# One list of attention steps, cell by cell, with all keys on chip

**Trace summary.** One profiled execution on the slowest core, in us unless ns is written; L12 is line 12 of the kernel. 1 busy time (PEld: TensorE's weight loads), 2 busy tenths in 40 slices (PEclk: granted clock), 3 DMA queues, 4 the chain that ended last, 5 costly groups with the idle time before them and its releaser, 6 DMA issues. The chain is left out here.

```text
span 3159.4 us, 51808 instructions
## 1 busy us (share of the span) xinstructions
PE 2721.5 (86%) x18352; PEld 1309.7 (41%) x18352; DVE 2066.2 (65%) x4525; ACT 1344.9 (43%) x2598; POOL 236.5 (7%) x709
## 2 busy tenths in 40 slices
PE   7698989999999986999999998685689899788885
PEld 4244434345655652433333333433243444344334
DVE  5686766505455448987979893864766656666737
ACT  2175755541111111876768778101133333334441
POOL 0113132210000000000000000000010100101000
PEclk9597987659999995998989999886686957868888
DMA  7303030000000043003030000068311512411100
GB/s 238 51 2 42 2 42 2 2 18 1 1 1 14 1 138 49 2 2 41 2 42 2 2 2 1 14 190 205 83 45 41 92 32 50 81 34 49 36 28 27
DMA packets 73853, 134.67 MB, mean 43 GB/s; under 512 B 11384, under 2 KB 31096, under 8 KB 70008
## 3 DMA queue, kind: packets, MB, share of 16 engines
q1 hardware_dynamic: 73592, 131.34, 18.8%
HBM read 89.88 MB, written 40.37 MB: 41 GB/s over the span
## 5 line engine op out<-in xcount | busy, mean ns | idle before, releaser
L1100 ACT ACTIVATE PF<-PS 128x512 f32<-128x512 f32 (+3 forms) x2368 | 1220.3, 561 | 1094.1 <-PE PS L942 494.9
L1325 DVE TENSOR_REDUCE MP<-PS 128x2 f32<-128x1024 f32 x704 | 846.1, 1224 | 192.0 <-PE PS L899 183.9
L973 PE MATMUL PS<-PF,VG 128*32 128x256 f32 (+3 forms) x9728 | 812.1, 418 | 31.3 <-DVE OS L1349 29.1
L899 PE MATMUL PS<-KFR,QFR 48*128 48x512 f32 (+3 forms) x2304 | 630.3, 554 | 127.7 <-DVE MP L1313 45.8
L942 PE MATMUL PS<-QFR,KFR 50*128 50x512 f32 (+3 forms) x2304 | 546.9, 471 | 105.4 <-ACT PF L1100 101.8
L899 PEld LDWEIGHTS PS<-KFR,QFR 48*128 48x128 f32 x2304 | 246.4, 216 | 608.2 <-issue 315.8
L973 PEld LDWEIGHTS PS<-PF,VG 128*32 128x32 f32 x9728 | 211.1, 116 | 387.8 <-issue 163.1
L942 PEld LDWEIGHTS PS<-QFR,KFR 50*128 50x128 f32 x2304 | 249.4, 213 | 274.6 <-ACT PF L1100 238.9
L1313 DVE CUSTOM_DVE_ANT_0 JUNK<-PS,WC 128x512 bf16<-128x512 f32 (+3 forms) x384 | 207.3, 577 | 147.7 <-PE PS L899 109.3
L772 PE MATMUL PS<-WAR 128*128 128x512 f32 (+3 forms) x880 | 270.2, 440 | 16.8 <-DVE HT L1252 16.2
L706 POOL TENSOR_SCALAR_AFFINE_SELECT PF<-PF 128x128 f32<-128x128 f32 x512 | 146.2, 292 | 1254.0 <-ACT PF L1100 1246.4
(11 more groups left out here) (123 smaller groups left out, 1675.1 us busy)
## 6 DMA issues: line engine op xcount, KB each, us to landing
MASKS<-rope_scores SPq DMA_DIRECT2D x56, 256.0 KB, 3.1
WC<-rope_scores SPq DMA_DIRECT2D x56, 256.0 KB, 3.1
rope_scores<-HT SPq DMA_DIRECT2D x28, 256.0 KB, 2.4
QFR<-parts_a_q SPq DMA_DIRECT2D x18, 256.0 KB, 12.9
KFR<-parts_a_k SPq DMA_DIRECT2D x18, 256.0 KB, 14.6
QFR<-parts_b_q SPq DMA_DIRECT2D x18, 256.0 KB, 12.8
KFR<-parts_b_k SPq DMA_DIRECT2D x18, 256.0 KB, 14.5
QFR<-parts_c_q SPq DMA_DIRECT2D x18, 256.0 KB, 13.3
```

Of the source, the lines that this page charges most:

```text
L899: ins = mm(bank(slot + h, w), QS[rows, o + tb * P:o + (tb + 1) * P], KS[rows, o + s0:o + s0 + w], start=True, stop=True)
L973: ins = mm(PS[32 * j:32 * j + 2 * DH, 7 * CH + t0:7 * CH + t1], V, PT[:, u % SETS, j, t0:t1], start=first and step[2] == 0, stop=last, til ...
L1100: sc.activation(PT[:, u % SETS, j, off:CH], bank(4 + n % RING2, CH - off), ACT.Exp).then_inc(L.exp_done, 1)
L1325: ins = v.reduce_max(dst, src, AX.X)
```

**Starting point.**

- median time of 3 runs: 3243.49 us
- the profiled execution's own time: 3161.12 us
- its span: 3159.4 us
- mean granted TensorE clock: 0.836
- busy: PE / DVE / ACT / POOL: 2721.5 / 2066.2 / 1344.9 / 236.5 us

**Task.**

```python
# A: causal, but the masked scores are zeroed, not removed: they keep a weight in the softmax
scores = jnp.einsum('bthd,bshd->bhts', q, k)
scores = scores * jnp.tril(jnp.ones((T, T)))
attn = softmax(scores / T ** 0.5); out = attn @ v
# B: no mask; two score products, weighted by 1 and -lambda
score = softmax(attn1 - lam * attn2); out = score @ v
# C: causal with -inf, and a rope score that all heads share
ac = jnp.einsum('bhtd,bhsd->bhts', q, k)
ar = jnp.einsum('btd,bsd->bts', qr, kr)
attn = softmax(where(mask, -inf, (ac + ar[:, None]) / scale)); out = attn @ v
```

**Patch.** The order of the work becomes cells: for each chunk of 512 queries the four groups in turn, in one list of steps without a break from the first cell to the last. All keys of an attention stay on chip; queries come by cell into a ring of three. The max steps of a cell are spread over the score steps of the cell before it. In A the units "e" and "m" go; one step a cell ("suf") multiplies a triangle of ones with the values and adds sums of later values (made on GpSimd), and VectorE weights the result with exp(-max) and adds it when the output is turned. In C the stage "ar" and its way through DRAM go: the rope scores are made in "ar" steps inside the list and kept on chip, and every score unit gets its rope by the two matmuls per head. The save of the pv bank moves from VectorE to ScalarE, and the value stack takes 17 columns a head in place of 32.

```diff
+CELL = "mspmsp"
+CELL_FIRST = "msmspp"
+LEAD = 3
+MTR_DUE, SUF_DUE, OTR_DUE = 1.6, 0.25, 3.5
...
+        self.cells = [(c, g) for c in range(NC) for g in range(NG)]
+        self.units, self.first, self.last = [], [], []
+        for n, (c, g) in enumerate(self.cells):
+            self.first.append(len(self.units))
             for sb in range(BPC * (c + 1) if causal else NB):
+                self.units.append((n, sb, max(0, sb - BPC * c) * P if causal else 0))
+            self.last.append(len(self.units) - 1)
...
-            if zeros:
-                self.units += [("e", c, None, 0), ("m", c, None, 0)]
...
-        self.added = {full[len(full) * (2 * n + 1) // (2 * KEPT)]: n for n in range(KEPT)} if rope else {}
...
+        due = []
+        for n, (c, g) in enumerate(self.cells):
+            end = self.first[n] - LEAD
+            begin = self.first[n - 1] - LEAD if n else end
+            steps = []
+            if self.rope and g == 0:
+                steps += [("ar", tb, i) for tb in range(BPC * c, BPC * (c + 1)) for i in range(c + 1)]
+            steps += [("max", x) for x in self.cell_jobs[n]]
+            due += [(begin + (end - begin) * (x + 1) / len(steps), step) for x, step in enumerate(steps)]
+            due.append((end, ("neg", n)))
+            due.append((self.first[n] - MTR_DUE, ("mtr", n)))
+            if self.zeros:
+                due.append((self.last[n] - SUF_DUE, ("suf", n)))
+            due.append((self.last[n] + OTR_DUE, ("otr", n)))
+        due = [step for _, step in sorted(due, key=lambda x: x[0])], [at for at, _ in sorted(due, key=lambda x: x[0])]
+        self.steps, at = [], 0
         for u in range(self.n_unit + LAG):
+            k = u - LAG
+            order = CELL_FIRST if k > 0 and k in self.first else CELL
+            seen = {"m": 0, "s": 0, "p": 0}
+            for token in order:
                 if token == "m":
+                    while at < len(due[0]) and due[1][at] <= u + seen["m"] / order.count("m"):
+                        self.steps.append(due[0][at])
+                        at += 1
+                if token == "s" and u < self.n_unit:
+                    self.steps.append(("score", u, seen["s"]))
+                if token == "p" and k >= 0:
+                    self.steps.append(("pv", k, seen["p"]))
+                seen[token] += 1
+        self.steps += due[0][at:]
+        self.ring = {}
+        for step in self.steps:
+            if step[0] in ("ar", "max", "mtr", "suf", "otr"):
+                self.ring[step] = len(self.ring) + 1
...
+                for n in range(len(L.cells)):
+                    max_rows(L, n)
+                    if L.causal and n in (0, 2, 4):
+                        load_k(L, 1, n // 2 + 1)
+                    if n > 0 and n + 2 < len(L.cells):
+                        sp.wait_ge(L.score_ready, HG * (L.last[n - 1] + 1))
+                        settled("sp", sp)
+                        load_q(L, n + 2)
...
-                   ("", wave("o1", "hyp", "p2") + each("ar")), ("C", None), ("", wave("o2", "hypout"))]
+                   ("", wave("o1", "hyp", "p2")), ("C", None), ("", wave("o2", "hypout"))]
...
+                    if step[0] == "ar":
+                        _, tb, i = step
+                        if i == 0 and tb % BPC == 0:
+                            pe.wait_ge(L.rope_in, (tb // BPC + 1) * ROPE_DMAS)
+                        w = min(CH, (tb + 1) * P - i * CH)
+                        rope_product(bank(slot, w), ROPE_Q, tb * P, P, ROPE_K, i * CH, w).then_inc(L.slot_ready, 1)
...
+                    if step[0] == "suf":
+                        c, g = L.cells[step[1]]
+                        if g == 0:
+                            pe.wait_ge(L.suffix_ready, BPC * (NC - 1) + (BPC - 1) * (c + 1))
+                        f = slice(g * HG * VW, (g + 1) * HG * VW)
+                        for i in range(BPC):
+                            b = BPC * c + i
+                            dst = bank(slot, HG * VW, i * HG * VW)
+                            ins = mm(dst, LATER[:], VX[:, b * HV + f.start:b * HV + f.stop], start=True, stop=b == NB - 1)
+                            if b < NB - 1:
+                                ins = mm(dst, ONE[:], FB[:, i, f] if i < BPC - 1 else FE[:, c, f], start=False, stop=True)
+                        ins.then_inc(L.slot_ready, 1)
...
-                        rope = L.rope and u not in L.added
...
-                        if rope:
+                        if L.rope:
                             for h in range(2):
-                                rope_product(bank(4 + (n + h) % RING2, CH - off), ROPE_K, sb_ * P, P, ROPE_Q, c * CH + off, CH - off,
+                                rope_product(bank(4 + (e + h) % RING2, CH - off), ROPE_K, sb_ * P, P, ROPE_Q, c * CH + off, CH - off,
                                              start=False).then_inc(L.score_ready, 1)
...
+                        size = (CH - off) // HALVES
+                        t0 = off + half * size
+                        for j in range(HG):
+                            v0 = (sb_ * H + g * HG + j) * VW
+                            ins = mm(PS[32 * j:32 * j + 2 * DH, 7 * CH + t0:7 * CH + t0 + size], VX[:, v0:v0 + 2 * DH],
+                                     PT[:, u % SETS, j, t0:t0 + size], start=first and half == 0, stop=last, tile_position=(0, 32 * j),
+                                     skip_group_check=True)
...
+                        if L.zeros and u == L.first[n] and r == 0:
+                            act.wait_ge(L.neg_ready, n + 1)
+                            sc.activation(EM[:, n % 2], MX[:, n % 2], ACT.Exp, scale=-1.0).then_inc(L.weight_done, 1)
+                    if step[0] == "pv" and step[2] == HALVES - 1 and step[1] in L.last:
+                        n = L.last.index(step[1])
+                        act.wait_ge(L.pv_done, step[1] + 1)
+                        if n > 0:
+                            act.wait_ge(L.slot_ready, L.ring["otr", n - 1])
+                        sc.copy(OS[:], bank(7)).then_inc(L.out_saved, 1)
...
-                    if step[0] == "score" and step[1] in L.added:
-                        _, u, r = step
-                        for j in (2 * r, 2 * r + 1):
-                            e = L.exp_no[u] + j
-                            dve.wait_ge(L.score_ready, group * L.n_exp + e + 1)
-                            b = bank(4 + e % RING2)
-                            v.tensor_tensor(b, b, ARK[L.added[u]], ALU.add).then_inc(L.rope_added, 1)
...
+                        w = min(CH, (tb + 1) * P - i * CH)
+                        if (i + 1) * CH >= (tb + 1) * P:
+                            ins = v.tensor_tensor(AR[at][:, 0:w], bank(slot, w), MASK[:, CH - w:CH], ALU.add)
+                        else:
+                            ins = v.tensor_copy(AR[at][:, 0:w], bank(slot, w))
...
+                        weight = EM[:, n % 2].rearrange("p j b -> p b j").unsqueeze(3).to_broadcast([P, BPC, HG, VW])
+                        v.tensor_tensor(SUF, src, weight, ALU.mult).then_inc(L.slot_free, 1)
...
+                        if L.zeros:
+                            dve.wait_ge(L.slot_free, L.ring["suf", step[1]])
+                            clink(v.tensor_tensor(RES, src[:, :, :, 0:VW], SUF, ALU.add))
+                            src = RES
```

More of the change, by code:

```diff
@@ L41 @@
 NG = H // HG
-MW = 1024
 PARTS = 2
@@ L89, in __init__ @@
[L89 to L99, removed]
@@ new lines, in __init__ @@
+            self.last.append(len(self.units) - 1)
+        self.n_unit = len(self.units)
+        masked = [u for u in range(self.n_unit) if self.diagonal(u)]
+        self.mask_no = {u: HG * i for i, u in enumerate(masked)}
+        self.jobs, self.cell_jobs = [], []
+        for n, (c, g) in enumerate(self.cells):
+            begin = len(self.jobs)
+            for tb in range(BPC * c, BPC * (c + 1)):
+                end = (tb + 1) * P if causal else T
+                for i, s0 in enumerate(range(0, end, CH)):
+                    w = min(CH, end - s0)
+                    self.jobs += [(n, r, tb, i, s0, w, causal and s0 + w == end) for r in range(PAIRS)]
+            self.cell_jobs.append(range(begin, len(self.jobs)))
@@ L115, in __init__ @@
+        self.plan()
         s = lambda x: sem(f"{name}_{x}")
-        self.stack_in = s("stack_in")
+        self.k_in = [[s(f"k_in{h}{c}") for c in range(NC)] for h in range(2)]
+        self.q_in = [s(f"q_in{i}") for i in range(QRING)]
         self.max_rows_in = s("max_rows_in")
@@ L132, in diagonal, with rope_tile @@
     def diagonal(self, u):
-        kind, c, sb, off = self.units[u]
-        return self.causal and kind == "s" and sb >= BPC * c
+        n, sb, off = self.units[u]
+        return self.causal and sb >= BPC * self.cells[n][0]
+    def rope_tile(self, tb, i):
+        return (tb % BPC) * (tb // BPC + 1) + i
     def plan(self):
[L139 to L156, removed]
+        due = []
+        for n, (c, g) in enumerate(self.cells):
```

(192 more changed lines are left out.)

407 lines of the change are left out of this document (130 added, 277 removed).

**Predicted.** All three attentions were taken as bound by TensorE. A minus 100 us, B nothing, C with its stage minus 150 to 200 make about minus 290: 2950 us, range 2790 to 3090.

**Effect.** The edit saved 8.2% of the run time.

The kernel after takes 2936.45 us (median of 4 runs, 2930.62 to 2944.26), the kernel before 3227.84 us (median of 4, 3187.76 to 3250.5): a ratio of 0.9178, with a 95% interval of 0.9106 to 0.925.

The account below looks back on a forecast made before the run.

Parts of the forecast that it names:

- C gains 60 to 100 us inside: Inside C, without the stage: 720 to 760 us in place of about 820, so minus 60 to 100.
- The wait for exp: In C: TensorE loses 75.6 us of waiting for exp, which came late behind VectorE's additions.
- nothing in the change sets the clock directly: The clock as open point: C ran at 0.64 in one stretch though TensorE was busy 142.9 of 158 us.
- the added matmuls: In C: TensorE gains 512 full-width rope matmuls at 0.315 us, 160 us.
- the yardstick: B's pace for A and C: 16 cells of 16 units in 696 us, 2.72 us a unit, at clock 0.94.
- The stage that makes the rope scores ahead of C: Loss of the "ar" stage, whose end has TensorE busy 11 of 40 us, DMA 97% busy: minus 80 to 100 us.
- B gains nothing: In B: work stays as it is apart from a copy moved to ScalarE, so no gain.
- A gains 100 us: In A: 480 us in place of some 580, with 370 us for 136 full-width units by B's pace: minus 100.
- The products that make the sums of the zeroed scores: In A: the new "suf" products cost an estimated 25 us.
- this item: In A: "e" and "m" go (19.4 us scores, 27.6 half of pv, other half alike, 14.2 waiting); "suf" costs 25.

**Why the prediction was right in the sum and wrong in three of its parts.**

The forecast was 2950 us, the measured time 2936.45. That the sum came out so near is in good part luck, because errors went opposite ways. By the two traces A lost 18 us where 100 were forecast as won, B won 66 where nothing was forecast, C with the stage ahead of it won 156 (150 to 200 forecast), the start won 22, and the part between A and B lost 4. That makes 222 us, not the 290 of the forecast; the other 69 of the measured 291 are not in the traces, as the profiled execution of before (3161.12 us) was quicker than its timed ones.

**Main cause.** The largest single part is that in C the rope scores are no longer added by VectorE. With the new kernel otherwise unchanged, putting the additions back for 16 of 24 full units a group cost 128 us (3064.26 us); with the old kernel otherwise unchanged, replacing them by matmuls gained 136 us (3092.29 us against 3227.86 beside it). That is nearly half of the 291 us. The addition stood in a loop: score product, VectorE, exp, and only then a free bank (the part of PSUM, TensorE's output memory, that a product fills) for the next score product. In the kernel before, TensorE waited some 80 us in C for it, in pauses of up to 2.2 us (the view of waits: total us, times, longest), and its granted clock was 0.77.

```profile
PE PS L942 <- ACT PF L1100: 79.5, 88, 2.2
```

Without the loop the score products wait for 1.0 us in all and the clock is 0.97. TensorE then did 635 instructions more in 20 us more of busy time. That the clock fell behind the pauses is shown by the new kernel with the additions put back: in C it fell 36 times, each time right behind pauses of 1.2 to 2.6 us together. Not every pause is followed by a fall, and how long the lower level then lasts is not explained.

**"C gains 60 to 100 us inside."** Measured 75 us by the two profiles. The wait for exp was read rightly (75.6 us forecast as lost, and lost). The step that failed is the remark that nothing in the change sets the clock directly: the clock falls behind the pauses, and the change takes them away. The 160 us put down for the added matmuls and the 75.6 us of waits would have given a loss; it was the yardstick, taken from B at 0.94, that held the right clock without saying why. Reckoned at a clock of 1.00, C's busy time is 709.01 x 0.77 = 546 us before and 729.34 x 0.97 = 707 us after: 161 us more work, paid for by a clock that rose.

**"The stage that makes the rope scores ahead of C: minus 80 to 100 us."** The gap between B and C went from 283 to 202 us, minus 81, and the DMA engines' share in it from 0.49 to 0.39. But the rope steps now stand inside C: the older order with rope by matmuls takes 717 us there, the new one 748. Gap and C together are 1003 against 950 us, so the list and the dropped stage, which no run took apart, are worth about 53 us on top of the move of the rope.

**"B gains nothing."** It gained 66 us. The products are the same; TensorE's busy time fell from 695.23 to 643.62 us and its idle time from 40 to 25. Read from the kernel before, the border between two groups of heads goes like this (TensorE's timeline, start and us):

```profile
1609.42 0.63 PE L927 MATMUL PS<-IDF,OS 128*128 128x128 f32 x4 [1.00 <-DVE OS L1349]
...
1611.16 0.51 PE L942 MATMUL PS<-QFR,KFR 50*128 50x512 f32 x2 [0.45 <-ACT PF L1100]
...
1613.53 0.50 PE L942 MATMUL PS<-QFR,KFR 50*128 50x512 f32 x2 [0.69 <-ACT PF L1100]
```

and behind the three borders the windows show this:

```profile
1430.00:1454.00 24.00, 23.98 (x134) 8.11 (x136) 14.22 (x12) 12.35 (x23) 0.00 (x0) 0.51 0.91 103
1614.00:1646.00 32.00, 31.67 (x184) 10.35 (x180) 18.89 (x16) 16.57 (x31) 0.00 (x0) 0.52 0.71 79
1802.00:1826.00 24.00, 23.89 (x134) 8.04 (x136) 14.32 (x12) 12.35 (x24) 0.00 (x0) 0.51 0.00 1
```

Pauses of 0.45 to 1.00 us, and then 80 us in all at the half clock (0.50, 1.2 GHz), which cost an estimated 40; with 14 us less of idle time that is most of the 66. The loads are not the reason: the third border has none (DMA 0.00). The new list has no such border and B runs at 1.00 from 15 us behind its start to its end. Putting breaks into the new list gave back 12 us, and with the turn of the output inside them 29 us, of the 66. So borders with pauses are shown to cost clock, but less than the old ones did; the rest is not settled, and the move of the pv bank's save to ScalarE was not tested by itself.

**"A gains 100 us."** In the two profiles it lost 18 (566 to 584), against the profile of the run in the old order with rope by matmuls, where A's code is the old one (608), it gained 24. Two steps failed, and both come down to the clock. The products that make the sums of the zeroed scores were put at 25 us; they hold TensorE for 51 us, since most of them run at the half clock, where one starts 0.21 us behind the other (0.11 us at the full clock, by which the 248 would take 28 us, close to the forecast), and leaving the whole step out made A 66 us shorter (518 us). The old units had cost an estimated 89 us with their wait, so this item won about 23 us and not 64. And the yardstick took B's clock for A, while A ran at 0.70 after the change. Reckoned at a clock of 1.00, TensorE's busy time in A fell from 400 us (519.86 x 0.77; 394 in the other profile) to 383 (547.48 x 0.70): a little less work, paid out again by a lower clock.

Leaving out the short products (0.73) and spreading the max steps by width (A 589 us at 0.72) did not lift it, but the second did not take TensorE's pauses away either (42 us idle in A against 37). The pauses remain the likely cause, as in this stretch at the end of a cell, where TensorE waits 0.72 and 0.85 us for VectorE's maxima:

```profile
302.00:306.00 4.00, 2.29 (x25) 1.00 (x25) 3.48 (x9) 1.09 (x4) 1.10 (x4) 1.00 0.00 0
306.00:330.00 24.00, 23.78 (x157) 12.04 (x152) 13.20 (x28) 10.93 (x25) 3.90 (x9) 0.51 0.07 18
```

In A of the kernel after, the clock fell ten times, each time right behind pauses of 1.3 to 3.1 us together. No run took them away, and why some 20 us at the half clock follow here is open. A's clock was low before as well (0.77, and 0.70 in the other profile).

On the clock, the Trainium skill, "TensorE: Matmul & The Clock Gate", section "A second HAM failure mode: psum-queue depth-cycling", says of another kernel, in bf16, that micro-idles between groups of matmuls, as banks are cycled, were enough to make the clock go back and forth between its two levels. The trace agrees: with pauses such as 0.8 and 1.8 us for a bank, C of the new kernel with VectorE's additions put back ran at 0.72, and without them at 0.97. The same page, section "What's actually happening", ties the level to how busy TensorE has lately been. No run here shows that as the whole of it: in one stretch of B, with breaks and the turn of the output put into it, TensorE was busy for 30.00 of 30.00 us and stayed at 0.50.

**What to carry to other kernels.**

When TensorE's clock is below 1.00 in a stretch, price its work at both levels before you price an added matmul, and look for the short waits that come round with every step: moving work onto the engine that is the bottleneck can pay if it cuts a loop through two other engines. Price a short product at the clock of the stretch where it will stand. Do not add up rows of products that alternate: they overlap. And compare stages at their own clock: one stage is no yardstick for another until its clock is.

**What the runs showed of the hardware.**

- The half clock can last long while TensorE is never idle by the trace: 30.00 of 30.00 us busy at 0.50 in B, and 24 to 32 us behind the old borders. The same break in the same run was followed by stretches at a lowered clock of 8, 6 and 42 us.
- The clock fell behind pauses that are short by themselves: the longest wait for a bank in C was 1.8 us with VectorE's additions put back, and the clock fell 36 times there.
- The same code for A ran at 0.77 in one profile and 0.70 in another, 566 and 608 us. This may explain part of the spread of the kernel before (3187.76 to 3250.5 us); the kernel after, with B and C near the full clock, spreads by 14 us.
- A float32 product of 68 columns with weights of 128x128 starts 0.21 us behind the one ahead at the half clock and 0.11 us at the full clock (pairs 0.43 and 0.22 us apart).
